# Four stacked graph layers on one core: the third layer's adjacency ring filled by half-units, and a new tile order in the second

## Chip, cores and metric

One core of a Trainium2 chip runs the whole program in one launch. The metric is the device time of that launch in microseconds; before the change its median is 751.55 us over 3 runs (749.23 to 752.75).

## What is computed

The input is a matrix x of 2048 nodes by 256 features and a sparse symmetric adjacency matrix adj of 2048 by 2048. Four graph layers follow each other, and each ends in a residual addition and a layer normalisation:

```python
x = _layernorm(x + _L0_gnn_ref(x, adj, ...), axis=-1)   # normalised adjacency times x, times W
x = _layernorm(x + _L1_gnn_ref(x, adj, ...), axis=-1)   # masked softmax of h @ h.T, times adj, times support
x = _layernorm(x + _L2_gnn_ref(x, adj, adj, ...), axis=-1)
x = _layernorm(x + _L3_gnn_ref(x, adj, ...), axis=-1)   # adj @ (x @ W.T + b)
```

The change touches the second and the third layer. Their cores are:

```python
# second layer (L1)
h = x @ edge_w
e = jnp.where(adj > 0, h @ h.T, NEG_BIG)
combined_att = jax.nn.softmax(x @ node_w, axis=0) * jax.nn.softmax(e, axis=1)
output = adj * combined_att @ (x @ weight) + bias
# third layer (L2)
attn_a = jax.nn.sigmoid(jnp.concatenate([adj_a @ x, x], axis=1) @ Wa.T + ba)   # attn_b alike, with Wb
e = jnp.where(adj_a != 0, jnp.exp(-jax.nn.leaky_relu(s_left[:, None] + s_right[None, :], 0.01)), 0.0)
x_a = e / (jnp.sum(e, axis=1, keepdims=True) + 1e-05) @ h
x_b = adj_b @ (x @ W_gcnb) + b_gcnb
return jax.nn.sigmoid(attn_a * x_a + attn_b * x_b)
```

## The kernel before

Each engine has one instruction list, written out by hand, and semaphores between the lists. Every large product is made from three products of split numbers: a high part that ScalarE copies (`high`), a low part that VectorE subtracts (`low`), and TensorE multiplies high by high, high by low and low by high. So a piece of work passes ScalarE, then VectorE, then TensorE.

**Second layer.** The loop runs over 16 tiles t of 128 rows. `score(t, c)` on TensorE makes the scores of tile t for one of four blocks of 512 columns, in one PSUM bank each (banks 0 to 3); blocks below the diagonal are transposed from kept ones. VectorE's `mask(t, s, c)` adds the mask to a block, moves it to SBUF and takes its maximum. After the fourth, `row_max` takes the row's maximum, ScalarE's `exponent(t, s)` makes the exponentials of the whole tile, and VectorE's `weight_rows` multiplies them by adj in two halves. The sum over columns of tile t - 1 runs beside that, in four quarters g: TensorE's `turn(t - 1, g)` transposes four blocks into bank 4 or 5 (even or odd g), ScalarE's `high` and VectorE's `low` split them, and TensorE's `weigh(t - 1, g)` multiplies them with the support rows. A bank of `turn` is free when the quarter two before has been split. Besides, VectorE's `take_rows(t - 2)` adds the finished rows and takes their variance, `mask_bias(t + 1)` prepares the next mask from adj rows loaded into `ring`; ScalarE's `keep(t, c)` keeps score blocks for later transposes, and `sum_dots(t - 3)` sums products that GpSimd's `multiply` made. `tile(t)` on TensorE and on VectorE and the loop over t on ScalarE are where the orders stand.

**Third layer.** adj transposed is worked in 4 chunks c of 512 columns, and each chunk in 8 halves h of two row tiles (128 by 1024 numbers, 512 KB). The running number is u = 8c + h. Rows 0 to 7 of `ring` hold the raw adj: four halves (`raw_half`). SyncE fills them by units of two halves, 1 MB in one transfer; `load(c, q)` waits until both halves that the unit replaces have been read, by the subtraction that makes the low part (`half_low`) and by the masking (`att_masked`):

```python
sp.wait_ge(half_low, c * NH + 2 * q - 2)
sp.wait_ge(att_masked, c * NH + 2 * q - 2)
```

ScalarE goes by `slot(u)`: `high(u + 3)` copies the raw half to `MH2` and needs the load, `leak(u + 2)` makes the scores of a half, `att_high_half(u)` copies the masked exponentials `EM` to `EH`, `exponent_half(u + 2)` makes the exponentials. VectorE goes, for each u: `masked_half(u)`, `add_z(u - 1)`, `att_low_half(u - 1)`, `adj_low(u + 2)`, and in some slots row work of the chunk before (`low_of`, `copy_rows`, `mix_rows`, `take_rows`, `normalise`). TensorE's `chunk(c)` does adj halves 0 to 2, then `rows(c - 1, j)` between further adj and att halves; `rows_e(c - 1, 0)` needs `TEL`, which VectorE makes in its slot h = 2. The last adj and att halves end the chunk. In the fourth layer the whole of `ring` holds adj, with transfers of 1 MB that the change leaves alone.

Of the kernel before, what the change touches and what calls it, by code (L numbers as in the profile page):

```python
# [16 lines left out]
P = 128  # L17
# [86 lines left out]
def graph_kernel(nc, T):  # L104
    with ExitStack() as ctx:
# [3 lines left out]
        def sem(name):  # L109
            return ctx.enter_context(nc.semaphore(name))  # L110
# [18 lines left out]

        flat_ring = ring[:, :, :].rearrange("p a b -> p (a b)")  # L130
        adj_units = T["adjT"].rearrange("(q r p) n -> q p r n", r=UJ, p=P)
        adj_rows = T["adj"].rearrange("(t p) n -> t p n", p=P)
        x_rows = T["x"].rearrange("(t p) d -> p t d", p=P)
        out_rows = T["out"].rearrange("(t p) d -> p t d", p=P)
# [556 lines left out]
        def _(pe):  # L691
# [50 lines left out]
            def tile(t):  # L742
                score(t, 0)
                turn(t - 1, 0)
                score(t, 1)
                score(t, 2)
                turn(t - 1, 1)
                weigh(t - 1, 0)
                score(t, 3)
                turn(t - 1, 2)  # L750
                turn(t - 1, 3)
                weigh(t - 1, 1)
                weigh(t - 1, 2)
                weigh(t - 1, 3)
# [36 lines left out]
        def _(act):  # L791
# [13 lines left out]
            def keep(t, c):  # L805

                if keeps(t, c):
                    act.wait_ge(masked, t * NC + c + 1)
                    b = max(t + 1, c * TC)
                    n = (c * TC + TC - b) * P  # L810
                    at = kept_block(t, b) * P
                    act.activation(ST[:, at:at + n], PS[:, c, CW - n:CW], ACT.Copy).then_inc(kept, 1)
# [9 lines left out]
            for t in range(1, NT - 1):  # L822
                high(t - 1, 0)
                keep(t, 0)
                high(t - 1, 1)
                keep(t, 1)
                if t >= 3:
                    sum_dots(act, t - 3)
                high(t - 1, 2)
                high(t - 1, 3)  # L830
                exponent(t, t % 2)
                keep(t, 2)
                keep(t, 3)
            for g in range(NU):
                high(NT - 2, g)
            exponent(NT - 1, 1)
            sum_dots(act, NT - 4)
            high_half(act, 0, 0)
            high_half(act, 0, 1)
# [43 lines left out]
        def _(v):  # L883
# [71 lines left out]
            def tile(t):  # L955

                s = t % 2
                mask(t, s, 0)
                low(t - 1, 1 - s, 0)
                mask(t, s, 1)  # L960
                mask(t, s, 2)
                low(t - 1, 1 - s, 1)
                mask(t, s, 3)
                row_max(t, s)
                low(t - 1, 1 - s, 2)
                low(t - 1, 1 - s, 3)
                if t >= 2:
                    take_rows(t - 2, s)
                if t < NT - 1:
                    mask_bias(t + 1, 1 - s, (t + 1) // 2)  # L970
                weight_rows(t, s)
                row_scale(t, s)
                if t >= 2:
                    normalise_tile(t - 2, s)
                steps.wait()
# [90 lines left out]
        w2_loaded, w3_loaded = sem("w2_loaded"), sem("w3_loaded")  # L1066
        w2_split, w3_split = sem("w2_split"), sem("w3_split")
        low_a, low_e = sem("low_a"), sem("low_e")
        unit_loaded = [sem(f"unit_loaded{i}") for i in range(2)]
        unit3_loaded = [sem(f"unit3_loaded{i}") for i in range(NU)]  # L1070
        high2, features2, high3, features3 = sem("high_2"), sem("features_2"), sem("high_3"), sem("features_3")
        diag_made, left_out, left_copied = sem("diag_made"), sem("left_out"), sem("left_copied")
# [17 lines left out]
        def _(sp):  # L1090
# [7 lines left out]
                    plan.append((Wgcn_raw[:, k, D + g:D + g + 1],  # L1098
                                 T[name][0, k * P:k * P + P].rearrange("(p o) -> p o", o=1)))

            def load(c, q):
                if c == 0 and q < 2:
                    sp.wait_ge(weighted, 2 * (NT - 1 + q))
                else:

                    sp.wait_ge(half_low, c * NH + 2 * q - 2)
                    sp.wait_ge(att_masked, c * NH + 2 * q - 2)
                sp.dma_start(ring[:, UJ * (q % 2):UJ * (q % 2) + UJ, :], adj_units[q, :, :, bass.ds(c * CW, CW)])\
                  .then_inc(unit_loaded[q % 2], 16)

            load(0, 0)
            load(0, 1)
            sp.wait_ge(job_act, len(jobs))
            sp.wait_ge(logits_ready, NT)
            sp.wait_ge(rows_read1, NT)
            load_all(sp, plan, w2_loaded)
            load(0, 2)
            load(0, 3)
            for c in range(1, NC):
                for q in range(NU):  # L1120
                    load(c, q)

            def load3(c, q):

# [39 lines left out]
                inverse_roots(pool, TC, c, var3, roots3)  # L1164

        def high_half(act, c, h):
            act.wait_ge(unit_loaded[(h // 2) % 2], (c * 2 + h // 4) * 16 + 16)
            if c * NH + h >= HS:
                act.wait_ge(adj_done, c * NH + h - HS + 1)
            act.activation(MH2[:, h % HS, :, :], raw_half(h), ACT.Copy).then_inc(half_high, 1)  # L1170
# [41 lines left out]
        def _(act):  # L1212
# [58 lines left out]

            def slot(u):

                if u + 3 < NC * NH:
                    high((u + 3) // NH, (u + 3) % NH)
                else:
                    high3_half(0, u + 3 - NC * NH)
                if u + 2 < NC * NH and u >= 2:
                    leak(act, (u + 2) // NH, (u + 2) % NH)
                if u >= 3:  # L1280
                    att_high_half(act, u // NH, u % NH)
                if u + 2 < NC * NH and u >= 2:
                    exponent_half(act, (u + 2) // NH, (u + 2) % NH)

# [432 lines left out]
```

## Time and profile before

| what | before |
|---|---|
| median of 3 runs | 751.55 us |
| profiled execution | 751.79 us |
| its span | 750.0 us |
| TensorE busy in it | 669.7 us (89%) |
| VectorE busy | 604.7 us (81%) |
| ScalarE busy | 372.0 us (50%) |
| GpSimd busy | 195.3 us (26%) |
| DMA engines busy, mean | 28.7% of the span |

The span is the profiled part of one execution; the execution itself takes 1.8 us more. TensorE's matmuls overlap each other, so a matmul's duration is longer than its share of the time: from start to start 12 matmuls of 512 columns take 2.80 us.

### The profile page before, as it was taken

To read this page: it belongs to the slowest core of one execution; us is meant where nothing else is said; L and a number is where in the kernel's file an instruction comes from. 1 tells how busy PE (TensorE), PEld (TensorE's weight loads), DVE (VectorE), ACT (ScalarE), POOL (GpSimd) and SP (SyncE) were. 2 spreads that over 40 slices of the span, in tenths; PEclk is the share of its full clock that TensorE was granted. 3 is DMA by queue.
4 is the path that set the end of the run, shared out by engine and by line. 5 is a ranking of instruction groups with operands and counts; after the bars stand their busy time and mean duration, and the time that the engine had idled before them with its cause. 6 is when DMAs were issued, how large, how long until landed. Compare 5 with 4: busy or idle time off the path is not lost.

```text
span 750.0 us, 10547 instructions
## 1 busy us (share of the span) xinstructions
PE 669.7 (89%) x3952; PEld 585.7 (78%) x3952; DVE 604.7 (81%) x1072; ACT 372.0 (50%) x603; POOL 195.3 (26%) x176
## 2 busy tenths in 40 slices
PE   6589799999899999998886969997998999799994
PEld 5579799988798989887764747886886887688883
DVE  4787967989778788988979868898898888876683
ACT  2234344534355656464577567675575543334330
POOL 4751680124023333433376000001001004600000
PEclk9799899999999999999999988998999999899998
DMA  9972004000311222223122311211311344354501
GB/s 317 380 283 79 1 1 155 1 1 1 113 57 60 110 65 105 91 79 113 57 91 59 112 57 60 108 58 58 111 57 56 113 168 134 108 173 154 182 13 45
DMA packets 36226, 74.74 MB, mean 100 GB/s; under 512 B 2768, under 2 KB 9552, under 8 KB 34128
## 3 DMA queue, kind: packets, MB, share of 16 engines
q1 hardware_dynamic: 36176, 74.07, 28.7%
q8 instruction: 32, 0.52, 0.3%
q14 instruction: 18, 0.15, 0.1%
HBM read 71.96 MB, written 2.10 MB: 99 GB/s over the span
## 4 chain that ended last, share of the span: by engine, by line
PE 32%; DVE 29%; ACT 7%; DMA 6%; issue 6%; POOL 2%; POOLq 0%; DVEq 0%; ACTq 0%; SPq 0%
PE PS L1439 8%; DMA ring<-adjT 6%; PE PS L156 6%; PE PS L707 5%; PE PS L736 4%; PE PS L170 4%; DVE ring L919 3%; DVE EM L1481 3%; DVE WL L910 3%; DVE EL L1489 2%; PE PS L724 2%; DVE bias_m L894 2%; ACT ring L1191 2%; PE PS L424 2%; DVE ML L1150 2%
## 5 line engine op out<-in xcount | busy, mean ns | idle before, releaser
L197 POOL TENSOR_TENSOR rstd<-rstd,mhalf 128x4 f32<-128x4 f32 x12 | 15.4, 1281 | 346.2 <-DVE rstd L192 346.2
L736 PE MATMUL PS<-UH,WH 128*128 128x256 f32 x256 | 76.2, 297 | 7.5 <-DVE WL L910 7.4
L424 PE MATMUL PS<-UH,MH 128*128 128x256 f32 x256 | 75.6, 295 | 7.6 <-DVE ML L481 7.6
L1150 DVE TENSOR_TENSOR ML<-ring,MH 128x1024 fp32r<-128x1024 f32 x54 | 65.9, 1221 | 18.0 <-ACT MH L1234 17.4
L802 ACT ACTIVATE WH<-PS 128x512 fp32r<-128x512 f32 x64 | 36.6, 597 | 78.1 <-PE PS L724 78.1
L424 PE MATMUL PS<-UH,ML 128*128 128x256 f32 x256 | 74.1, 289 | 0.0
L424 PE MATMUL PS<-UL,MH 128*128 128x256 f32 x256 | 74.1, 289 | 0.0
L736 PE MATMUL PS<-UL,WH 128*128 128x256 f32 x256 | 73.6, 287 | 0.0
L736 PE MATMUL PS<-UH,WL 128*128 128x256 f32 x256 | 73.6, 287 | 0.0
L156 PE MATMUL PS<-EH,UH 128*128 128x512 f32 x128 | 55.7, 435 | 7.9 <-DVE EL L1489 7.9
L899 DVE CUSTOM_DVE_ANT_0 ring<-PS,bias_m 128x512 f32<-128x512 f32 x64 | 42.7, 685 | 23.8 <-PE PS L707 17.5
L1234 ACT ACTIVATE MH<-ring 128x1024 fp32r<-128x1024 f32 x32 | 33.9, 1060 | 55.8 <-PE PS L1439 45.4
L1170 ACT ACTIVATE MH<-ring 128x1024 fp32r<-128x1024 f32 x32 | 33.6, 1052 | 56.5 <-DMA ring<-adjT 56.2
L1489 DVE TENSOR_TENSOR EL<-EM,EH 128x1024 fp32r<-128x1024 f32 x32 | 39.6, 1237 | 27.2 <-ACT EH L1205 27.2
L867 POOL TENSOR_TENSOR row_dots<-X,GW 128x256 f32<-128x256 f32 x64 | 50.6, 823 | 38.7 <-DVE X L944 35.1
L156 PE MATMUL PS<-MH,UH 128*128 128x512 f32 x128 | 51.9, 406 | 6.9 <-DVE ML L1150 4.8
L424 PEld LDWEIGHTS PS<-UH,MH 128*128 128x128 f32 x256 | 50.9, 199 | 8.9 <-issue 8.6
L736 PEld LDWEIGHTS PS<-UH,WH 128*128 128x128 f32 x256 | 50.1, 196 | 9.2 <-issue 9.2
L351 ACT ACTIVATE MH<-A,dis 128x512 fp32r<-128x512 f32 x48 | 34.7, 723 | 45.2 <-PE PS L424 45.2
L1439 PE MATMUL PS<-MH,UH 128*128 128x512 f32 x128 | 52.6, 411 | 4.0 <-DVE UL L1180 3.9
L156 PE MATMUL PS<-EH,UL 128*128 128x512 f32 x128 | 52.6, 411 | 0.0
L156 PE MATMUL PS<-EL,UH 128*128 128x512 f32 x128 | 52.5, 410 | 0.0
(190 smaller groups left out, 2049.0 us busy)
## 6 DMA issues: line engine op xcount, KB each, us to landing
ring<-adjT SPq DMA_DIRECT2D x36, 1024.0 KB, 5.1
ring<-adj SPq DMA_DIRECT2D x16, 1024.0 KB, 4.7
A<-adjT SPq DMA_DIRECT2D x12, 1024.0 KB, 14.3
X<-x SPq DMA_DIRECT2D x4, 512.0 KB, 11.3
out<-X SPq DMA_DIRECT2D x4, 512.0 KB, 5.2
bias<-b SPq DMA_DIRECT2D x3, 128.0 KB, 4.8
A<-W_saT SPq DMA_DIRECT2D x1, 256.0 KB, 3.3
W0T_sb<-W0T SPq DMA_DIRECT2D x1, 256.0 KB, 3.7
```

Of the source, the lines that this page charges most:

```text
L156: last = pe.matmul(PS[:, bank + k, :], u[:, jt, fc], m, start=(jt == 0 and n == 0), stop=(jt == NT - 1 and n == 2))
L351: act.activation(MH[:, n % SLOTS0, :], A[c][:, t, :], ACT.Copy, scale=dis[:, t:t + 1]).then_inc(high0, 1)
L424: last = pe.matmul(PS[:, 2 * c + i // 2, (i % 2) * D:(i % 2) * D + D], m[:, n % SLOTS0, cols], u[:, t, :], start=False, stop=(t == NT - 1 ...
L707: last = pe.matmul(PS[:, c, off:], a[:, k, rows], b[:, k, cols], start=(k == 0 and n == 0), stop=(k == DK - 1 and n == 2))
L736: last = pe.matmul(PS[:, 6 + t % 2, 0:D], w[:, jt, :], u[:, jt, :], start=(jt == 0 and n == 0), stop=(jt == NT - 1 and n == 2))
L802: act.activation(WH[:, UJ * g:UJ * g + UJ, :].rearrange("p t i -> p (t i)"), PS[:, 4 + g % 2, :], ACT.Copy).then_inc(turned_high, 1)
L867: pool.tensor_tensor(row_dots[:, g, :], X[:, t, :], GW[:, g, :], ALU.mult).then_inc(multiplied, 1)
L899: v.tensor_tensor_reduce(S[:, s, cols], PS[:, c, :], bias_m[:, cols], 1.0, -3.0e38, ALU.add, ALU.max, mx[:, s, c:c + 1]).then_inc(masked, 1)
L1150: eng.tensor_tensor(ML2[:, h % HS, :, :], raw, MH2[:, h % HS, :, :].bitcast(F32), ALU.subtract).then_inc(half_low, 1)
L1234: act.activation(MH2[:, h % HS, :, :], ring[:, HJ * h:HJ * h + HJ, :], ACT.Copy)\
L1439: last = pe.matmul(PS[:, c * 2 + k, :], u[:, jt, fc], m[:, h % HS, r, :], start=(jt == 0 and n == 0), stop=(jt == NT - 1 and n == 2))
L1489: v.tensor_tensor(EL[:, h % HS, :, :], EM[:, h % 2, :, :], EH[:, h % HS, :, :].bitcast(F32), ALU.subtract).then_inc(att_low, 1)
```

## The change

It has two parts. In the third layer, SyncE loads each half by itself (512 KB) as soon as the half that it replaces has been read; each slot of the ring has its own semaphore. ScalarE's slot does `leak` and `att_high_half` ahead of `high`, and `exponent_half` after it. In the second layer, TensorE does the fourth score block ahead of the first quarter of the sum, and the third `turn` ahead of it too; ScalarE does the exponential ahead of the last `high`, and `sum_dots` last; VectorE does the last `low` after `take_rows` and `mask_bias`. All instructions other than the loads stay the same in number and size.

```diff
@@ second layer, TensorE, tile(t)
                 score(t, 2)
                 turn(t - 1, 1)
-                weigh(t - 1, 0)
                 score(t, 3)
                 turn(t - 1, 2)
+                weigh(t - 1, 0)
                 turn(t - 1, 3)
@@ second layer, ScalarE
                 keep(t, 1)
+                high(t - 1, 2)
+                exponent(t, t % 2)
+                high(t - 1, 3)
+                keep(t, 2)
+                keep(t, 3)
                 if t >= 3:
                     sum_dots(act, t - 3)
-                high(t - 1, 2)
-                high(t - 1, 3)
-                exponent(t, t % 2)
-                keep(t, 2)
-                keep(t, 3)
-            for g in range(NU):
+            for g in range(3):
                 high(NT - 2, g)
             exponent(NT - 1, 1)
+            high(NT - 2, 3)
             sum_dots(act, NT - 4)
@@ second layer, VectorE, tile(t)
                 low(t - 1, 1 - s, 2)
-                low(t - 1, 1 - s, 3)
                 if t >= 2:
                     take_rows(t - 2, s)
                 if t < NT - 1:
                     mask_bias(t + 1, 1 - s, (t + 1) // 2)
+                low(t - 1, 1 - s, 3)
                 weight_rows(t, s)
@@ third layer, SyncE
-            def load(c, q):
-                if c == 0 and q < 2:
-                    sp.wait_ge(weighted, 2 * (NT - 1 + q))
+            def load(c, h):
+                u = c * NH + h
+                if u < HS:
+                    sp.wait_ge(weighted, 2 * (NT - 1 + h // 2))
                 else:
-                    sp.wait_ge(half_low, c * NH + 2 * q - 2)
-                    sp.wait_ge(att_masked, c * NH + 2 * q - 2)
-                sp.dma_start(ring[:, UJ * (q % 2):UJ * (q % 2) + UJ, :], adj_units[q, :, :, bass.ds(c * CW, CW)])\
-                  .then_inc(unit_loaded[q % 2], 16)
+                    sp.wait_ge(half_low, u - HS + 1)
+                    sp.wait_ge(att_masked, u - HS + 1)
+                sp.dma_start(raw_half(h), adj_halves[h, :, :, c * CW:c * CW + CW]).then_inc(half_loaded[h % HS], 16)
@@ third layer, ScalarE
         def high_half(act, c, h):
-            act.wait_ge(unit_loaded[(h // 2) % 2], (c * 2 + h // 4) * 16 + 16)
+            act.wait_ge(half_loaded[h % HS], (c * 2 + h // HS) * 16 + 16)
@@
             def slot(u):
+                if u + 2 < NC * NH and u >= 2:
+                    leak(act, (u + 2) // NH, (u + 2) % NH)
+                if u >= 3:
+                    att_high_half(act, u // NH, u % NH)
                 if u + 3 < NC * NH:
                     high((u + 3) // NH, (u + 3) % NH)
                 else:
                     high3_half(0, u + 3 - NC * NH)
-                if u + 2 < NC * NH and u >= 2:
-                    leak(act, (u + 2) // NH, (u + 2) % NH)
-                if u >= 3:
-                    att_high_half(act, u // NH, u % NH)
                 if u + 2 < NC * NH and u >= 2:
                     exponent_half(act, (u + 2) // NH, (u + 2) % NH)
```

The loops that call `load` run over 8 halves instead of 4 units; HS is 4 and NH is 8.

## Rows read from the trace of the kernel before

**Rows 1.** The page: busy time, share of the span and instructions, by engine.

```profile
PE 669.7 (89%) x3952; PEld 585.7 (78%) x3952; DVE 604.7 (81%) x1072; ACT 372.0 (50%) x603; POOL 195.3 (26%) x176
```

**Rows 2.** Windows, second layer's tiles and third layer: length, busy of each engine, clock, DMA.

```profile
215.00:386.00 171.00, 157.17 (x1181) 146.30 (x1180) 143.34 (x324) 94.92 (x224) 62.31 (x73) 0.99 0.24 87
386.00:627.00 241.00, 215.81 (x969) 173.80 (x967) 208.37 (x285) 153.06 (x206) 28.18 (x16) 0.95 0.27 87
```

**Rows 3.** Waits from 214.78 to 361 us: total, times, longest.

```profile
DVE ring L899 <- PE PS L707: 14.6, 10, 1.5
...
PE PS L736 <- DVE WL L910: 4.6, 6, 1.1
```

**Rows 4.** Windows by tile, 11 of them, the last two and the sum.

```profile
337.31:349.14 11.83, 10.42 (x86) 9.94 (x85) 10.29 (x25) 6.20 (x15) 4.28 (x6) 1.00 0.25 90
349.14:360.90 11.76, 10.34 (x88) 9.90 (x87) 10.29 (x25) 6.02 (x15) 4.28 (x6) 1.00 0.25 91
sum 133.48, PE 124.89 PEld 116.13 DVE 113.59 ACT 73.78 POOL 47.17; mean PE 11.35 PEld 10.56 DVE 10.33 ACT 6.71 POOL 4.29
```

**Rows 5.** Timeline of VectorE in one tile: start, duration, instruction, idle time before it.

```profile
308.51 0.69 DVE L899 CUSTOM_DVE_ANT_0 ring<-PS,bias_m 128x512 f32<-128x512 f32 x1 [1.43 <-PE PS L707]
...
312.05 1.22 DVE L894 TENSOR_SCALAR bias_m<-ring 128x2048 f32<-128x2048 f32 x1
```

**Rows 6.** Timeline of TensorE, same tile: first matmul of `weigh`, first of `score(t, 3)`.

```profile
305.41 0.35 PE L736 MATMUL PS<-UH,WH 128*128 128x256 f32 x1 [0.56 <-DVE WL L910]
...
306.92 0.40 PE L707 MATMUL PS<-HH 128*128 128x512 f32 x1
```

**Rows 7.** Timeline of ScalarE, same tile.

```profile
308.95 1.09 ACT L802 ACTIVATE WH<-PS 128x512 fp32r<-128x512 f32 x2 [0.19 <-PE PS L724]
309.92 2.01 ACT L797 ACTIVATE ring<-ring,nmax 128x2048 f32<-128x2048 f32 x1
```

**Rows 8.** Waits from 395 to 610 us, third layer.

```profile
ACT MH L1170 <- DMA ring<-adjT: 56.2, 12, 8.2
DVE EL L1489 <- ACT EH L1205: 27.2, 12, 4.4
```

**Rows 9.** Timeline of TensorE: one matmul of the second layer, five of the third.

```profile
366.94 0.35 PE L736 MATMUL PS<-UH,WH 128*128 128x256 f32 x1 [2.80 <-DVE WL L910]
...
437.94 0.80 PE L156 MATMUL PS<-EH,UH 128*128 128x512 f32 x1 [2.25 <-DVE EL L1489]
...
450.35 0.80 PE L156 MATMUL PS<-EH,UH 128*128 128x512 f32 x1 [4.38 <-DVE EL L1489]
...
465.67 0.39 PE L170 MATMUL PS<-SaH,TEH 128*128 128x256 f32 x1 [1.16 <-DVE TEL L1498]
...
522.30 0.58 PE L170 MATMUL PS<-SaH,TEH 128*128 128x256 f32 x1 [5.01 <-DVE TEL L1498]
...
579.41 0.39 PE L170 MATMUL PS<-SaH,TEH 128*128 128x256 f32 x1 [3.61 <-DVE TEL L1498]
```

**Rows 10.** Windows behind two of TensorE's waits, columns as in rows 2.

```profile
366.94:370.00 3.06, 3.06 (x27) 3.06 (x28) 2.05 (x6) 0.00 (x0) 0.00 (x0) 1.00 0.29 111
450.35:454.40 4.05, 4.05 (x10) 3.22 (x11) 4.05 (x6) 4.05 (x7) 0.00 (x0) 0.50 0.00 0
```

**Rows 11.** DMA issues: size and us from issue to landing.

```profile
ring<-adjT SPq DMA_DIRECT2D x36, 1024.0 KB, 5.1
RE<-W_sa SPq DMA_DIRECT2D x1, 256.0 KB, 2.7
out<-X SPq DMA_DIRECT2D x1, 512.0 KB, 7.6
```

**Rows 12.** Timeline of VectorE and ScalarE in the third layer, three instructions that waited.

```profile
449.07 1.22 DVE L1489 TENSOR_TENSOR EL<-EM,EH 128x1024 fp32r<-128x1024 f32 x1 [2.09 <-ACT EH L1205]
...
515.43 1.06 ACT L1170 ACTIVATE MH<-ring 128x1024 fp32r<-128x1024 f32 x1 [7.93 <-DMA ring<-adjT]
...
518.69 1.23 DVE L1489 TENSOR_TENSOR EL<-EM,EH 128x1024 fp32r<-128x1024 f32 x1 [1.91 <-ACT EH L1205]
```

More of the change, by code:

```diff
@@ L131, in graph_kernel @@
         adj_units = T["adjT"].rearrange("(q r p) n -> q p r n", r=UJ, p=P)
+        adj_halves = T["adjT"].rearrange("(h r p) n -> h p r n", r=HJ, p=P)
         adj_rows = T["adj"].rearrange("(t p) n -> t p n", p=P)
@@ L1068, in graph_kernel @@
         low_a, low_e = sem("low_a"), sem("low_e")
-        unit_loaded = [sem(f"unit_loaded{i}") for i in range(2)]
+        half_loaded = [sem(f"half_loaded{i}") for i in range(HS)]
         unit3_loaded = [sem(f"unit3_loaded{i}") for i in range(NU)]
@@ L1099, in _ @@
                                  T[name][0, k * P:k * P + P].rearrange("(p o) -> p o", o=1)))
-            def load(c, q):
-                if c == 0 and q < 2:
-                    sp.wait_ge(weighted, 2 * (NT - 1 + q))
-                else:
-                    sp.wait_ge(half_low, c * NH + 2 * q - 2)
-                    sp.wait_ge(att_masked, c * NH + 2 * q - 2)
-                sp.dma_start(ring[:, UJ * (q % 2):UJ * (q % 2) + UJ, :], adj_units[q, :, :, bass.ds(c * CW, CW)])\
-                  .then_inc(unit_loaded[q % 2], 16)
-            load(0, 0)
-            load(0, 1)
+            def load(c, h):
+                u = c * NH + h
+                if u < HS:
+                    sp.wait_ge(weighted, 2 * (NT - 1 + h // 2))
+                else:
+                    sp.wait_ge(half_low, u - HS + 1)
+                    sp.wait_ge(att_masked, u - HS + 1)
+                sp.dma_start(raw_half(h), adj_halves[h, :, :, c * CW:c * CW + CW]).then_inc(half_loaded[h % HS], 16)
+            for h in range(HS):
+                load(0, h)
             sp.wait_ge(job_act, len(jobs))
@@ L1116, in _ @@
             load_all(sp, plan, w2_loaded)
-            load(0, 2)
-            load(0, 3)
+            for h in range(HS, NH):
+                load(0, h)
             for c in range(1, NC):
-                for q in range(NU):
-                    load(c, q)
+                for h in range(NH):
+                    load(c, h)
             def load3(c, q):
```

## The prediction

> **What bounds the kernel now.** I read the page first: TensorE is busy for 669.7 of 750.0 us, so at most 80 us of idle time are there to be won, in all four layers [rows 1]. The windows by stretch come next. In the second layer's tiles TensorE is busy for 157.2 of 171 us and in the third layer for 215.8 of 241 us [rows 2]; the change reaches only these two, that is 14 and 25 us of idle time. VectorE is close behind in both (143 and 208 us), so a gap on TensorE can be closed only as far as VectorE allows.
>
> Then the waits, stretch by stretch. In the second layer the largest wait of VectorE is for scores (14.6 us in 10 waits), while TensorE waits little, the most for low parts (4.6 us) [rows 3]. The timeline of one tile shows it: VectorE stands still for 1.43 us ahead of the fourth mask, L899, and is nearly without a gap from there on [rows 5]. TensorE makes those scores only after the first quarter of the sum, which first waits 0.56 us for its low part and then takes 1.51 us, from 305.41 to 306.92 [rows 6]. The fourth mask releases the row maximum, the exponential and the weighted rows, with which the next tile begins: it is on the loop of the tile.
>
> In the third layer ScalarE waits 56.2 us for the ring's loads, in 12 waits, and VectorE waits 27.2 us for ScalarE's `EH`, also in 12 [rows 8]. That is one chain: `high(u + 3)` stands first in ScalarE's slot and waits for its 1 MB; `att_high(u)`, whose input is there, is queued behind it; VectorE is queued behind `att_high(u)`. At 515.43 ScalarE has waited 7.93 us and at 518.69 VectorE 1.91 us [rows 12]. TensorE pays in five places of this layer [rows 9]: 2.25, 4.38, 1.16, 5.01 and 3.61 us.
>
> **Second layer, part by part.** No instruction is added. (a) `score(t, 3)` passes `weigh(t - 1, 0)`. VectorE's idle 1.4 us ahead of the fourth mask goes, and TensorE fills its own wait for the first low part with scores. (b) The exponential passes one `high`, half of the 1.09 us that two of them take, and `sum_dots` [rows 7]. (c) The last `low` waits on VectorE until after `take_rows` and `mask_bias`; the work is the same, its place is later. (d) The adj row of the next tile is wanted about 1.4 us earlier. It is asked for when the weighted rows are done, 2.4 us into a tile (two halves of about 1.2 us), and lands 5.1 us later by the row for 1 MB [rows 11], at 7.5. The mask preparation, 1.22 us, is the last work ahead of the next tile's start [rows 5], so it begins 10.9 us into a tile of 12.1 us; less 1.4 and the 0.6 of a `low` it begins at 8.9. Hidden.
>
> What then bounds a tile is the longer of the two engines. TensorE cannot go below its busy time, 124.89 us over 11 tiles. VectorE cannot go below 10.29 us and about 0.26 us of small waits, say 10.55 us. Only in the last two tiles is TensorE below that (10.42 and 10.34), which adds 0.13 + 0.21 = 0.34. So 133.48 - 124.89 - 0.34 = 8.2 us are won over 11 tiles [rows 4]: little in each of the early ones, where TensorE has nearly no gap, and 1.2 us in the late ones. Ahead of that VectorE's first tile comes forward once by the quarter it no longer waits for, 1.4 us. In the last tile the exponential comes 1.4 us forward, and behind it one `high` of 0.5 us is new: 0.9 us. Together 10.5 us. Bounds: if the rearranged order makes a new bubble of 0.3 us at each change between transposes and products in 13 tiles, 4 us less (6.5); above, VectorE's small waits too could go, 0.26 in the DVE-bound half, 1.5 us more (12).
>
> **Third layer, part by part.** (e) A half is asked for when the same slot's half has been read, four halves back. Its reader `high(u)` is in ScalarE's slot u - 3, now behind `att_high(u - 3)`, so it runs at least one VectorE slot of four instructions (three of 1.14 us from start to start and the masking, 4.55 us) plus one copy (0.95 us) after the request: 5.5 us. Landing: 256 KB took 2.7 us and 1 MB 5.1 us [rows 11], so I take 3.5 us for 512 KB between them, with 2.7 and 5.1 as ends; even 5.1 stays under 5.5, so all 12 waits for loads go but for the first of the fourth layer, whose transfers are unchanged. Twice as many requests on SyncE's queue cost nothing: the layer's weights stand behind the first four, which wait for the same weighted rows as the two units did, and behind the others stand only further loads.
> The Trainium skill (DMA: Bandwidth & Descriptors, Bandwidth) speaks against this part: it wants transfers of at least 1 MiB for three quarters of the peak. By it the halves would move fewer bytes per us; the sum stays, since the DMA engines are busy for 0.27 of this stretch.
> (f) `att_high(u)` no longer stands behind `high(u + 3)`, so VectorE's 27.2 us of idle time on `EH` [rows 8] go, except the one behind `copy_left(3)`, which waits for TensorE. What that is worth is read at TensorE's five waits.
> First chunk, wait at 450.35: the `EL` that ends it waited 2.09 us for `EH` [rows 12], and the `high` of 0.95 us in the slot at 437.94 is now behind it: 3.0 us. Behind this wait TensorE's clock is 0.50 for 4.05 us, ten matmuls [rows 10], that is half speed, the lower of its levels (1.2 GHz): 2.0 us lost. Behind the 2.80 us at 366.94 the clock stayed at 1.00 [rows 9, 10], so I take it that the 1.4 us which are left cost none. The 1.16 us at 465.67 go, as VectorE is by then more than that ahead. First chunk: 3.0 + 2.0 + 1.2 = 6.2 us.
> Second boundary, 522.30: 1.91 us of VectorE's idle time stood in the chain [rows 12], and VectorE enters it further ahead of TensorE, by about 1.6 us, since earlier waits on `EH` have gone as well; more it cannot be ahead, because `copy_rows` waits for TensorE's `rows`. 3.5 of 5.01 us go, 1.5 stay. The clock's dip behind it: again about 1.5 us (2.0 as above, less as some row products are short). 5.0 us.
> Third boundary, 579.41: VectorE is already as far ahead as it can be; only the 1.9 us go, and 1.5 us of clock. 3.4 us.
> Behind that there is no wait worth the name; the stretch ends in TensorE's products. Sum 6.2 + 5.0 + 3.4 = 14.6, taken as 15 since small waits at 442 and 621 are in it. Bounds: if the clock drops all the same behind the 1.5 us that stay, 5 us less (10); if VectorE's waits went entirely and TensorE had none left at both boundaries, 3 us more (18).
>
> **Sum.** 751.8 (profiled execution) - 10.5 - 15 = 726.3 us. The execution lies 0.2 us above the median of the runs, so the same to rounding; I say **726.5 us**. The fourth layer begins from the same kind of state and only moves forward.
>
> **Rivals.**
> 1. *Both parts work as above*: 720 to 733 us. For it: the two waits have plain causes in the order of the lists. Chance 0.78.
> 2. *The halves land as late as the units.* If a load waits in the queue behind the one before, as the 512 KB that took 7.6 us did behind 1 MB [rows 11], 7.6 - 5.5 = 2.1 us of wait return in every half, about what 4 us in every second half is now, and the third layer keeps only what the order of ScalarE's slot gives in the first chunk, 1 us of wait and 2 us of clock. 751.8 - 10.5 - 3 = 738 us. Against it: requests come about one every 4.5 to 5.6 us, so they hardly overlap. Chance 0.08.
> 3. *The second layer is TensorE's alone.* VectorE's idle time then only moves to another place: TensorE's busy time leaves out short bubbles of weight loads. Only TensorE's own waits for low parts go, 4.6 us [rows 3]. 751.8 - 4.6 - 15 = 732 us. Chance 0.09.
> 4. *Slower: the last quarter.* `low(3)` now stands behind the exponential (2.0 us), a copy (0.5 us), `take_rows` and `mask_bias`, and `weigh(t - 1, 3)` waits for it at the tile's end. By the rows the fourth mask ends 1.4 us earlier, near 6.7 us after the tile's start (in the tile shown it starts 3.5 us ahead of the mask preparation, that is at 7.4, and takes 0.7 [rows 5]); exponential and copy end near 9.6, `mask_bias` near 9.9, `low(3)` at 10.6. TensorE reaches the last quarter near 10.3 in a late tile, later in an early one: a wait of 0.3 us, which VectorE's own bound hides. It decides only if `low(3)` came 2.0 us later than that in each of 13 tiles (25.5 / 13); at 2.5 us the kernel takes 758 us. Nothing of that length stands there. Chance 0.03.
> 5. *No change to be told.* The gaps come back elsewhere, for instance in lower clock behind new waits: 751 us. Chance 0.02.
>
> **How the numbers follow.** A measurement of this kernel tells about 0.5% (3.8 us) from no change. Faster holds cases 1 to 3 and leaves 0.95, same 0.02, slower 0.03. The likeliest is 726.5. Its bounds are 751.8 - 12 - 18 = 722 and 751.8 - 6.5 - 10 = 735; rival 2 reaches 738. I widen below to 719 for a TensorE whose clock stays at 1.00 through more of the third layer (0.95 now, rows 2). Range 719 to 738, which leaves out about 0.17.
>
> **What the profile after would show.** Second layer: VectorE's wait L899 for scores below 4 us, tiles of about 12.2 us early and 10.6 us late; wrong if TensorE's waits for `WL` grow beyond 0.5 us per tile. Third layer: 512 KB loads landing in about 3.5 us; ScalarE's waits for `ring<-adjT` in single figures instead of 56.2; VectorE's waits for `EH` down to one of 4 to 7 us; TensorE's waits near 1.5 us at both boundaries and the clock at 1.00 behind them. The prediction fails if those boundary waits stay at 3 us or more, if loads are still waited for, or if the clock falls as often as now.

## The result: faster, at the predicted time, with two terms off in opposite directions

The changed kernel takes 724.9 us (median of 4 runs, 722.8 to 726.69) against 751.87 us before (4 runs): a ratio of 0.9646, 95% interval 0.9605 to 0.9687. The profiled execution has a span of 724.6 us, 25.4 us less than before; the forecast's sum was 25.5 us. But of these the second layer gave 14.0 us where 10.5 were forecast, and the third 11.4 us where 15 were.

The page after, its first lines (as [rows 1]):

```profile
span 724.6 us, 10577 instructions
...
PE 663.5 (92%) x3952; PEld 584.0 (81%) x3952; DVE 604.1 (83%) x1072; ACT 373.4 (52%) x603; POOL 194.2 (27%) x176
```

TensorE has the same 3952 matmuls and is busy for 6.2 us less. In all that follows "busy" counts some of the cost of waiting too: ahead of a wait a matmul no longer overlaps with the next one, and behind a wait or at the lower clock it lasts longer.

To see where the time went, both executions are cut at the same instructions: the weighting of tile 3 and that of tile 14 in the second layer (VectorE's L919 before, L921 after), TensorE's first product of the third layer, and its `rows_e(c, 0)` at the three chunk boundaries and at the end. First the windows of the kernel before; columns are as in [rows 2].

```profile
227.42:360.90 133.48, 124.89 (x945) 116.13 (x944) 113.59 (x255) 73.78 (x175) 47.17 (x56) 1.00 0.25 88
360.90:389.82 28.92, 22.37 (x159) 19.90 (x158) 22.98 (x52) 17.16 (x36) 14.82 (x16) 0.94 0.21 74
389.82:465.67 75.85, 61.52 (x237) 46.96 (x237) 62.87 (x63) 53.80 (x81) 15.25 (x9) 0.91 0.25 78
465.67:522.30 56.63, 51.62 (x248) 42.70 (x248) 50.55 (x78) 35.98 (x47) 1.98 (x1) 0.98 0.22 75
522.30:579.41 57.11, 53.50 (x248) 44.31 (x248) 50.73 (x78) 36.10 (x47) 1.97 (x1) 0.96 0.23 74
579.41:626.13 46.72, 45.78 (x218) 37.73 (x218) 40.80 (x67) 22.97 (x30) 5.17 (x2) 0.96 0.40 136
626.13:750.00 123.87, 110.25 (x524) 90.49 (x524) 85.81 (x162) 38.80 (x43) 19.61 (x10) 0.95 0.34 114
```

The same cuts in the kernel after:

```profile
227.13:348.75 121.62, 121.43 (x946) 116.35 (x944) 113.67 (x254) 73.55 (x180) 47.10 (x55) 1.00 0.27 96
348.75:375.84 27.09, 22.20 (x167) 19.76 (x168) 22.78 (x52) 18.61 (x42) 13.44 (x15) 1.00 0.23 79
375.84:446.15 70.31, 60.38 (x237) 46.18 (x237) 62.62 (x63) 54.37 (x82) 15.27 (x9) 0.93 0.29 92
446.15:499.40 53.25, 51.63 (x249) 42.69 (x249) 50.47 (x78) 38.63 (x49) 1.98 (x1) 1.00 0.23 80
499.40:554.19 54.79, 53.19 (x249) 43.85 (x249) 50.55 (x78) 37.10 (x47) 1.96 (x1) 0.97 0.23 77
554.19:600.71 46.52, 45.75 (x219) 37.73 (x219) 40.72 (x67) 20.45 (x26) 5.17 (x2) 0.96 0.39 125
600.71:724.60 123.89, 110.11 (x524) 90.39 (x524) 85.79 (x162) 38.80 (x43) 19.58 (x10) 0.95 0.34 114
```

| stretch | before | after | won | forecast |
|---|---|---|---|---|
| up to tile 3 | 227.42 | 227.13 | 0.3 | 1.4 |
| 11 tiles | 133.48 | 121.62 | 11.9 | 8.2 |
| last tile and passage to the third layer | 28.92 | 27.09 | 1.8 | 0.9 |
| third layer, first chunk | 75.85 | 70.31 | 5.5 | 6.2 |
| up to the second boundary | 56.63 | 53.25 | 3.4 | 3.5 |
| up to the third boundary | 57.11 | 54.79 | 2.3 | 3.4 |
| last piece | 46.72 | 46.52 | 0.2 | 1.5 to 1.9 |
| behind it | 123.87 | 123.89 | 0.0 | 0 |

The forecast gave each boundary a sum, 5.0 and 3.4 us, of the wait ahead of it and 1.5 us of clock behind it. A stretch here ends with the wait, so the clock's 1.5 us stand one row lower: 3.5, then 1.5 + 1.9, then 1.5 and up to 0.4 for small waits.

**In the tiles** VectorE hardly waits any more: of the 14.6 us for scores [rows 3] 2.8 are left, and its rows of the last three tiles show no bracket, that is no idle time, at all. These are its rows from the weighting of tile 13 to that of tile 14, 10.27 us; the fourth mask at 344.37 follows the second `low` at once, and the exponential's result is there when the last `low` is done.

```profile
338.48 2.35 DVE L921 TENSOR_TENSOR ring<-ring 128x1024 f32<-128x1024 f32 x2
...
343.77 0.69 DVE L912 TENSOR_TENSOR WL<-PS,WH 128x512 fp32r<-128x512 f32 x1
344.37 0.68 DVE L901 CUSTOM_DVE_ANT_0 ring<-PS,bias_m 128x512 f32<-128x512 f32 x1
...
347.02 1.22 DVE L896 TENSOR_SCALAR bias_m<-ring 128x2048 f32<-128x2048 f32 x1
348.15 0.68 DVE L912 TENSOR_TENSOR WL<-PS,WH 128x512 fp32r<-128x512 f32 x1
348.75 1.22 DVE L921 TENSOR_TENSOR ring<-ring 128x1024 f32<-128x1024 f32 x1
```

**In the third layer** the waits of [rows 8] have turned. These are the waits of the kernel after from 375 to 602 us: ScalarE waits for TensorE and VectorE, not for loads of the third layer (the 7.5 us are the two transfers of 1 MB for the fourth), and VectorE's one wait for `EH` is 7.0 us long.

```profile
ACT MH L1172 <- PE PS L157: 14.1, 11, 1.7
ACT EH L1207 <- DVE EM L1483: 12.6, 8, 2.8
...
ACT sleft L1211 <- PE PS L1338: 11.1, 1, 11.1
...
ACT MH L1236 <- DMA ring<-adjT: 7.5, 2, 4.4
DVE EL L1491 <- ACT EH L1207: 7.0, 1, 7.0
```

TensorE's waits there, from its timeline after; they answer to [rows 9]:

```profile
423.84 0.50 PE L157 MATMUL PS<-EH,UH 128*128 128x512 f32 x1 [1.32 <-DVE EL L1491]
...
428.80 0.66 PE L157 MATMUL PS<-EH,UH 128*128 128x512 f32 x1 [1.89 <-DVE EL L1491]
...
434.06 0.50 PE L157 MATMUL PS<-EH,UH 128*128 128x512 f32 x1 [0.66 <-DVE EL L1491]
...
499.40 0.39 PE L171 MATMUL PS<-SaH,TEH 128*128 128x256 f32 x1 [1.62 <-DVE TEL L1500]
...
554.19 0.38 PE L171 MATMUL PS<-SaH,TEH 128*128 128x256 f32 x1 [1.60 <-DVE TEL L1500]
```

The two boundary waits are 1.62 and 1.60 us, where 1.5 were forecast. The DMA view after has the halves landing in 3.6 us (3.5 forecast):

```profile
ring<-adjT SPq DMA_DIRECT2D x32, 512.0 KB, 3.6
```

### The profile page after: what moved, and what is told of

It is laid out like the page before. It is cut to its first block, busy times and chain, and to the rows that moved or that the text cites. A ratio compares the mean times of both kernels' runs of the same rounds, so it can differ in the third digit from the quotient of the medians.

```text
span 724.6 us, 10577 instructions
## 1 busy us (share of the span) xinstructions
PE 663.5 (92%) x3952; PEld 584.0 (81%) x3952; DVE 604.1 (83%) x1072; ACT 373.4 (52%) x603; POOL 194.2 (27%) x176
## 4 chain that ended last, share of the span: by engine, by line
PE 46%; DVE 26%; issue 5%; ACT 2%; POOL 2%; POOLq 0%; DVEq 0%; ACTq 0%
PE PS L157 13%; PE PS L737 8%; PE PS L1441 8%; PE PS L171 6%; PE PS L708 5%; PE PS L725 3%; DVE EL L1491 2%; DVE EM L1483 2%; DVE Zacc L1555 2%; DVE ring L901 2%; DVE ring L921 2%; PE PS L425 2%; DVE WL L912 2%; DVE stats L185 1%; DVE X L204 1%
## 5 line engine op out<-in xcount | busy, mean ns | idle before, releaser
L1236 ACT ACTIVATE MH<-ring 128x1024 fp32r<-128x1024 f32 x32 | 33.9, 1060 | 54.5 <-PE PS L1441 45.3
L912 DVE TENSOR_TENSOR WL<-PS,WH 128x512 fp32r<-128x512 f32 x64 | 43.8, 687 | 10.8 <-ACT WH L803 10.7
L425 PEld LDWEIGHTS PS<-UL,MH 128*128 128x128 f32 x256 | 51.6, 202 | 0.3
L1441 PE MATMUL PS<-ML,UH 128*128 128x512 f32 x128 | 51.8, 405 | 0.0
L425 PEld LDWEIGHTS PS<-UH,ML 128*128 128x128 f32 x256 | 51.4, 201 | 0.0
```

Of the source, the lines that this page charges most:

```text
L425: last = pe.matmul(PS[:, 2 * c + i // 2, (i % 2) * D:(i % 2) * D + D], m[:, n % SLOTS0, cols], u[:, t, :], start=False, stop=(t == NT - 1 ...
L912: v.tensor_tensor(WL[:, w, :].rearrange("p t i -> p (t i)"), PS[:, 4 + g % 2, :], WH[:, w, :].rearrange("p t i -> p (t i)").bitcast(F32), ...
L1236: act.activation(MH2[:, h % HS, :, :], ring[:, HJ * h:HJ * h + HJ, :], ACT.Copy)\
L1441: last = pe.matmul(PS[:, c * 2 + k, :], u[:, jt, fc], m[:, h % HS, r, :], start=(jt == 0 and n == 0), stop=(jt == NT - 1 and n == 2))
```

## The experiments

Twelve kernels ran, four on one chip at a time, each group beside the kernel before on its own chip (medians there 754.9, 754.1 and 754.8 us). Ratios are to that. The table also gives two lengths from each profiled execution, cut as above: the 11 tiles, and the third layer from TensorE's first product to the last `rows_e(3, 0)`. These tell single microseconds apart, where a ratio's interval is 3 us wide to each side. The diffs are excerpts, some with several calls on one line.

| kernel | median us | ratio (95%) | 11 tiles | third layer |
|---|---|---|---|---|
| before | 751.87 | 1 | 133.48 | 236.31 |
| after | 724.9 | 0.9646 (0.9605 to 0.9687) | 121.62 | 224.87 |
| second_only | 738.82 | 0.9779 (0.9727 to 0.9831) | 121.61 | 238.52 |
| halves_only | 729.27 | 0.9652 (0.9612 to 0.9692) | 121.62 | 228.14 |
| order_only | 725.34 | 0.9602 (0.9565 to 0.9638) | 121.62 | 224.54 |
| pe_order_only | 736.09 | 0.9745 (0.9705 to 0.9786) | 131.31 | 224.56 |
| low3_first | 746.08 | 0.9898 (0.9868 to 0.9929) | 138.27 | 224.87 |
| lists_only | 744.99 | 0.9880 (0.9853 to 0.9908) | 137.15 | 222.94 |
| rows_late | 720.61 | 0.9565 (0.9536 to 0.9594) | 121.62 | 218.48 |
| left_early | 717.42 | 0.9514 (0.9487 to 0.9542) | 121.62 | 216.17 |
| both_moves | 714.36 | 0.9480 (0.9445 to 0.9514) | 121.62 | 212.03 |
| both_units | 714.11 | 0.9460 (0.9427 to 0.9493) | 121.61 | 212.12 |
| three_moves | 715.01 | 0.9478 (0.9447 to 0.9509) | 121.62 | 212.06 |
| four_moves | 713.33 | 0.9459 (0.9430 to 0.9488) | 121.62 | 211.43 |

### The third layer: loads or order?

**second_only**: the changed kernel with the third layer as before (loads of 1 MB, `high` first in the slot).

> The changed kernel with the third layer put back: loads of 1 MB units and ScalarE's slot in its old order; the second layer keeps its new order. If the parts add as the two traces say (13.9 us won up to the third layer's first product, 11.4 us in the third layer), this gives 751.9 - 14 = 738 us and VectorE waits again some 27 us for EH. Rival, that the forecast's split was right (10.5 and 15 us) and the third layer's share is hidden by something else: 741 us.

738.8 us; the third layer takes 238.5 us, 13.7 more than after, with 56.3 us of ScalarE's waits for loads and 26.9 us of VectorE's for `EH`. The part that is the third layer's is shown.

**halves_only**: loads by halves, the slot's old order:

```diff
             def slot(u):
-                leak(u + 2); att_high_half(u)
                 high(u + 3)
+                leak(u + 2); att_high_half(u)
                 exponent_half(u + 2)
```

> The changed kernel with ScalarE's slot in its old order (high first), loads by halves kept. If the loads are what counted, it is as fast as the changed kernel, 725 us. My theory: no waits for loads are left, but in the first chunk att_high is again behind one high (0.95 us), and high itself waits for TensorE's adj halves, so 1 to 3.5 us slower, 726 to 728.5 us. If the order is what counted, 735 us or more.

The third layer takes 228.1 us, 3.3 more than after: between the theories' ends, as mine had it. The ratios of this kernel and the changed one do not differ; against order_only below, on the same chip, it is 3.9 us slower (727.1 to 731.2 us against 724.1 to 726.8). ScalarE now waits 41.8 us for TensorE (the slots of `MH2`) with `att_high` behind it, and VectorE 11.5 us for `EH`.

**order_only**: the slot's new order, loads of 1 MB units:

```diff
-                    sp.wait_ge(half_low, u - HS + 1)
-                    sp.wait_ge(att_masked, u - HS + 1)
+                    sp.wait_ge(half_low, c * NH + 2 * q - 2)
+                    sp.wait_ge(att_masked, c * NH + 2 * q - 2)
```

(The transfer and its semaphore are those of the kernel before, too.)

> The changed kernel with loads of 1 MB units, the slot's new order kept. Rival 2 of the prediction says that without early loads only 3 of the third layer's microseconds stay: 733 us or more. The theory that the queueing of att_high behind a load was the harm, not the late load: ScalarE still waits for loads (over 30 us), but VectorE's waits for EH stay near those of the changed kernel and the time is 725 to 727 us.

725.3 us, and 224.5 us in the third layer: as fast as the changed kernel. Yet ScalarE still waits for its loads in 12 places, in the waits of this kernel:

```profile
ACT MH L1172 <- DMA ring<-adjT: 27.5, 12, 4.0
```

So 27.5 us of waiting for transfers cost nothing once only `high` and the exponential two slots ahead stand behind them. That the clock did not merely hide a cost is shown by pe_order_only below: it loads by halves, its clock fell at the same places in the third layer, and it takes 224.56 us there against 224.54. The mechanism was the queueing behind a late load, not the late load. Rival 2 of the prediction, by which the order alone keeps 3 us, is refuted, and loading by halves, half of the change's title, is worth nothing beside the order; without the order (halves_only) it wins 10.4 of second_only's 238.5 us.

### The second layer: three lists, one order

**pe_order_only**: TensorE's new order, ScalarE's and VectorE's old lists.

```diff
-                low(t - 1, 1 - s, 2); take_rows(t - 2, s); mask_bias(t + 1); low(t - 1, 1 - s, 3)
+                low(t - 1, 1 - s, 2); low(t - 1, 1 - s, 3); take_rows(t - 2, s); mask_bias(t + 1)
```

(ScalarE's list alike: `sum_dots`, both `high`, then the exponential.)

> The changed kernel with the second layer's ScalarE and VectorE lists put back; TensorE's new order kept. If the fourth score block's place is the whole of the gain, within 1 us of the changed kernel (725 us). If the exponential has to pass the last high and the last low too: the last high waits on TensorE's fourth turn, which is now behind the first quarter of the sum, so the exponential and with it the next tile's rows start about 1.5 us later than in the changed kernel; in the late tiles, where VectorE is the bound, that shows: 5 to 12 us slower, 730 to 737 us.

The tiles take 131.3 us: of 11.9 us won only 2.2 are TensorE's order alone. VectorE now waits 15.8 us for `WH`, since `turn(t - 1, 3)` comes later and both `high` and both `low` wait for it ahead of the exponential.

**low3_first**: as after, but with VectorE's `low(t - 1, 3)` directly behind `low(t - 1, 2)` (the diff above, without ScalarE's part).

> The changed kernel with VectorE's last low put back behind the third, ahead of take_rows and mask_bias; ScalarE still does the exponential ahead of the last high. My theory: VectorE then waits for the last high, which ScalarE makes only behind the 2.1 us of the exponential: row maximum, one low of 0.6 us, then some 1.9 us idle in every tile. In the late tiles, where VectorE is the bound, each tile is 1.5 to 2 us longer (10.28 to about 12.1), in the early ones nearly nothing: 8 to 12 us slower than the changed kernel, 734 to 738 us. Rival: the place of low is of no weight, since VectorE has time: 725 us.

Slower than I expected: 746.1 us, 138.3 us in the tiles, which is 4.8 more than before the change. VectorE stands idle for 2 us in each tile, until the `high` behind the exponential is done; its timeline in a late tile:

```profile
348.84 0.68 DVE L912 TENSOR_TENSOR WL<-PS,WH 128x512 fp32r<-128x512 f32 x1
...
351.57 0.69 DVE L912 TENSOR_TENSOR WL<-PS,WH 128x512 fp32r<-128x512 f32 x1 [2.05 <-ACT WH L803]
```

I had left the early tiles out, as bound by TensorE; but there too TensorE waits for the weighted rows of each tile, which come late: 0.8 us in the early tiles and 1.4 in the late ones, 11.8 us in all.

**lists_only**: ScalarE's and VectorE's new lists, TensorE's old order.

```diff
                 turn(t - 1, 1)
-                score(t, 3)
-                turn(t - 1, 2)
                 weigh(t - 1, 0)
+                score(t, 3)
+                turn(t - 1, 2)
                 turn(t - 1, 3)
```

> The changed kernel with TensorE's tile order put back in the second layer; ScalarE's and VectorE's new lists kept. The three orders work only together, says my theory: the fourth scores are 1.5 us late again, and the last low now follows the exponential, so the last quarter of the sum on TensorE waits for it: tiles of 12 us and more, 737 to 745 us. Rival: the lists of ScalarE and VectorE are the whole gain, 725 us.

745.0 us; 137.2 us in the tiles, 3.7 more than before. Both waits are there: VectorE 15.2 us for scores in 13 waits, TensorE 12.9 us for low parts in 14. Of the three lists one alone gives 2 us, these two pairs lose 4 and 5, and all three win 12. The gain is not a sum over the parts of the diff. (The third pair, TensorE's and VectorE's, and the two other lists alone were not run.)

### What TensorE still waited for

**rows_late**: the variance of chunk c - 2 behind `TEL`.

```diff
-                if c >= 2 and h == 0:
+                if c >= 2 and h == 2:
                     take_rows(c - 2)
                     variances(v, chunk_tiles(c - 2), var2)
-                if c >= 2 and h == 1:
+                if c >= 2 and h == 3:
```

> The changed kernel with VectorE's take_rows and variances of chunk c - 2 (5.3 us with normalise) moved from the slots h = 0 and 1 to h = 2 and 3, behind the making of TEL. My theory: TensorE's 1.6 us waits at the two chunk boundaries are VectorE's row work ahead of TEL; they go (3.2 us), and so does the clock's fall behind them where it comes (up to 1.5 us each): 719 to 722 us. Rival: TensorE's wait there is set by ScalarE's copy of the sums (copy_e): no change, 725 us.

720.6 us; the third layer takes 6.4 us less (218.5 against 224.9), and both boundary waits are gone. The waits were 3.2 us together, and TensorE is busy for 3.7 us less, which I put down to the clock; a new wait of 0.7 us near the end takes some back. The boundary waits were VectorE's row work, as the expectation had said. Behind the third layer, though, this kernel takes 126.70 us where the changed one takes 123.89: at the start of the fourth layer TensorE now waits a second time. The wait comes with the moved row work, as left_early, whose third layer ends as early, does not have it:

```profile
621.61 0.77 PE L1441 MATMUL PS<-MH,UH 128*128 128x512 f32 x1 [3.01 <-DVE UL L1182]
```

**left_early**: the products that `copy_left(3)` waits for come two adj halves earlier.

```diff
                 adj(0, h)
-            left_rows(pe, 3)
+                if h == 5:
+                    left_rows(pe, 3)
```

> The changed kernel with TensorE's left_rows(3) moved from behind adj half 7 to behind adj half 5 of the first chunk. My theory: ScalarE's copy_left(3) then no longer holds att_high(5) back by 11 us, VectorE's 7.0 us wait for EH goes, and so do TensorE's waits of 1.3, 1.9 and 0.7 us with one fall of the clock (1.5 us): 5.4 us less, 719.5 us. Rival: VectorE is behind there with its own work (weight splits): TensorE waits as long for EL, 724 to 725 us.

717.4 us, more than expected: 8.7 us less in the third layer. The waits of 1.3, 1.9 and 0.7 us and VectorE's 7.0 are gone. From adj half 4 to the first of the two boundary waits it takes 95.48 us against 102.61, of which 3.9 are the waits; 1.6 us more come in the next piece, which holds the same work:

```profile
490.17:543.40 53.23, 51.63 (x248) 42.70 (x248) 50.46 (x78) 37.00 (x47) 1.96 (x1) 1.00 0.24 80
```

Against 54.79 us at a clock of 0.97 after (499.40 to 554.19 above): here the clock did not fall behind a wait of the same length, 1.60 us. So these 1.6 us may belong to this one execution and not to the move.

**both_moves**: both diffs.

> The changed kernel with both moves, rows_late and left_early. If the two waits are independent of each other the gains add: 714 to 717 us, with no wait of TensorE over 1 us between the fourth adj half and the last att half of the third layer, but for a longer one at the last att half, since the row work of chunk 1 comes later. Rival: VectorE becomes the bound once its waits are gone, and half of it comes back: 719 us.

714.4 us. The gains in the third layer, 6.4 and 8.7, give 12.8 together. TensorE's idle time there adds up (2.7 and 3.9 us less, 6.6 together), its busy time does not (3.7 and 4.8, 6.3 together); what is missing is the clock's share, which rows_late and left_early each had part of. Of rows_late's loss in the fourth layer 1.5 us are left (125.41 against 123.89 us).

**both_units**: both moves with 1 MB units.

> The kernel with both moves (rows_late, left_early), its loads put back to 1 MB units. In the changed kernel the halves were worth nothing beside the slot's order. If that holds where TensorE has hardly a wait left, 714 to 715 us. Rival: with the two moves the late loads become the next bound, since ScalarE's high and exponent then wait for them: 717 us or more.

714.1 us and 212.1 us in the third layer, as both_moves. ScalarE waits 26.8 us for loads there, and TensorE has no wait for it.

**three_moves**: both moves, and for tile 1

```diff
                 high(t - 1, 2)
+                if t == 1:
+                    high(t - 1, 3)
                 exponent(t, t % 2)
-                high(t - 1, 3)
+                if t > 1:
+                    high(t - 1, 3)
```

> The kernel with both moves, and ScalarE's old order (both last copies ahead of the exponential) for tile 1 of the second layer alone, where VectorE's list is the old one. In the trace after, the last low of tile 0 waits 1.77 us there and all of tile 2 starts 1.2 us late. 1.2 us less than with both moves, 713 us; rival, that TensorE's products of tile 0 are the bound there all the same: no change, 714 us.

No change, 715.0 us: my reading was wrong. VectorE's 1.77 us wait is gone, but its next wait for scores is 3.05 us, where it was 1.43 in both_moves: TensorE's products bound this tile, as the rival said. From TensorE's wait ahead of tile 0's sum to tile 2's first scores it takes 8.30 us here and 8.31 in both_moves. In the changed kernel the stretch was 9.33 us for another reason, its clock; before and after, the same 8 turns and 48 products:

```profile
194.19:202.50 8.31, 8.31 (x56) 8.13 (x57) 5.47 (x8) 4.15 (x6) 0.00 (x0) 0.79 0.12 25
```

```profile
194.36:203.69 9.33, 9.33 (x57) 9.33 (x57) 5.47 (x8) 4.04 (x6) 0.00 (x0) 0.68 0.04 5
```

**four_moves**: three_moves, and the split of adj half 4 ahead of other work on ScalarE and VectorE:

```diff
+            high(0, 4)
             split_high(act, 3, normed1, high2)
             sum_dots(act, NT - 1)
             copy_left(act, 2)
-            high(0, 4)
@@
             split_low(v, 2, high2, features2)
+            v.wait_ge(half_low, 4)
+            adj_low(4)
             masked_half(v, 0, 2)
             add_z(0, 1)
             att_low_half(v, 0, 1)
             split_low(v, 3, high2, features2)
-            v.wait_ge(half_low, 4)
-            adj_low(4)
+            v.wait_ge(dots_taken, 4 * NT)
             left_diagonals(v, 3)
```

> As three_moves, with the third layer's half 4 of adj split earlier: ScalarE's high(0, 4) ahead of the last split of the features and of sum_dots, VectorE's low for it ahead of the third masking. TensorE's wait of 4.8 us there goes, but the next adj half then waits about 3.5 us for its low part, because VectorE is busy without a gap: 1.5 to 2 us less, 711 us. Rival: the wait only moves, and the clock falls a second time: no change or 1 us more.

713.3 us, not to be told from three_moves (the intervals overlap); the third layer is 0.6 us shorter. The 4.8 us wait became 0.3, 0.35 and 3.40 us: it moved to the next adj half, as the rival said it might. The four last kernels are all faster than both the kernel before and the changed one, by 5.2 to 5.4%, and by 1.7 to 1.9% (their ratios divided by 0.9646, which was measured on another chip).

## Why the prediction was right, and where it was not

**What bounds, and the two chains.** Right, and shown: the scores' late place in the tile, and `att_high` queued behind `high`'s wait. Both waits went (14.6 to 2.8 us, 27.2 to 7.0 us). Rival 3, by which only 4.6 us are won in the second layer, is refuted by the 14.0.

**(a) to (d), the 11 tiles: the right mechanism, the wrong size, 8.2 for 11.9 us.** The term that failed is the lower bound of a tile: I took TensorE's busy time, 12.29 us in an early tile, as its floor. That tile now takes 12.08 us with the same work, from one weighting to the next:

```profile
227.13:239.21 12.08, 12.08 (x89) 11.23 (x88) 10.57 (x25) 7.21 (x19) 4.29 (x5) 1.00 0.24 88
```

Matmuls overlap, but not across a wait: the last ones ahead of it then count as busy to their end. Before, four transposes ahead of a wait:

```profile
316.35 0.60 PE L724 MATMUL PS<-ident,ring 128*128 128x128 f32 x4
317.48 0.35 PE L736 MATMUL PS<-UH,WH 128*128 128x256 f32 x1 [0.53 <-DVE WL L910]
```

After, the same four, and the next product starts 0.36 us behind their start:

```profile
302.32 0.60 PE L725 MATMUL PS<-ident,ring 128*128 128x128 f32 x4
302.68 0.36 PE L737 MATMUL PS<-UH,WH 128*128 128x256 f32 x1
```

So 0.24 us of this wait's cost stood in the busy time. Over the 11 tiles busy time fell from 124.89 to 121.43 us, where the forecast held it fixed. It is the waits and not the order of the products: low3_first, with the changed kernel's order on TensorE but 14 waits, is busy for 124.83 us there. VectorE's floor was too high too: I kept 0.26 us of small waits for ScalarE's copies, and a late tile is 10.27 us instead of 10.55. Of the 3.7 us missed 0.8 are VectorE's (three tiles of 0.27) and the rest TensorE's. The measured 14.0 us of the second layer lie above the bound of 12 that the forecast gave.

**The first tile, 1.4 us.** Right in size, hidden by the clock: from tile 2's first scores to its weighting it took 12.28 us before and 10.83 after, 1.45 less; ahead of it 1.0 us was lost to a clock of 0.68 instead of 0.79.

**The passage, 0.9 us.** 1.8; and most of it is again the clock. Behind a wait of 1.95 us before and one of 1.38 after the same 56 instructions ran:

```profile
378.44:386.63 8.19, 8.19 (x56) 8.19 (x57) 3.98 (x13) 4.96 (x13) 4.60 (x5) 0.79 0.21 80
```

```profile
365.49:372.14 6.65, 6.65 (x56) 6.65 (x57) 3.72 (x12) 4.71 (x13) 4.43 (x5) 1.00 0.29 101
```

Of these 1.5 us 0.5 may have come back in the wait ahead of the third layer (1.82 us against 1.30). So the order itself won 0.3 to 0.8 us of the 1.8.

**(e), the loads.** Their landing (3.6 us) and that no wait for them is left are right. What the forecast did not see is that this does not matter: order_only has the waits and loses nothing. The rule that the Trainium skill gives (DMA: Bandwidth & Descriptors, Bandwidth), to move at least 1 MiB at a time, would have cost nothing to follow here: both_units, with transfers of 1 MB, is as fast as both_moves; no run here shows a harm from the halves either.

**(f), the order of the slot.** Right in the size of its waits: the three in the first chunk fell by 3.2 us together (3.0 forecast), and 1.62 and 1.60 us are left at the boundaries (1.5), with one long wait for `EH` behind `copy_left(3)`. Not foreseen was that TensorE, no longer held up elsewhere, runs into this one delay three times (1.32, 1.89, 0.66) where it had met it as 2.25, 0.49 and 4.38.

**The clock: the step that failed.** Of 15 us in the third layer 5 were to come from a clock that stays up (2.0, 1.5, 1.5), on the one row behind the 2.80 us wait [rows 9, 10]. TensorE's busy time in the third layer fell by 1.5 us, from 212.43 to 210.95, and I take that, as an estimate, as all the clock gave. In the first chunk 5.5 us are 4.4 of waits (4.2 forecast) and 1.1 of clock (2.0). Of the 3.4 and 2.3 us up to the two boundaries the waits are 3.4 and 2.0, so nearly no clock. The windows behind the 5.01 us wait before and behind the 1.62 us wait after:

```profile
522.30:525.90 3.60, 3.60 (x13) 3.21 (x14) 3.60 (x4) 2.33 (x3) 0.00 (x0) 0.50 0.37 70
```

```profile
499.40:503.00 3.60, 3.60 (x15) 3.07 (x16) 3.60 (x4) 2.92 (x4) 0.00 (x0) 0.68 0.30 108
```

It fell behind both, only less deep. In left_early, behind a wait of 1.60 us at the same place, with the same work ahead of it:

```profile
490.17:493.80 3.63, 3.63 (x20) 3.13 (x21) 3.63 (x4) 2.96 (x4) 0.00 (x0) 1.00 0.30 102
```

Seven kernels have these two boundary waits of 1.60 to 1.62 us. The mean clock behind them was 0.64 to 0.69 in 9 of the 14 cases and 1.00 in 5; behind the four waits of 3.6 and 5.0 us in before and second_only it was 0.72 or 0.50. So a short wait can bring the lower level (1.2 GHz) or not, at the same instruction. What decides it is left open. The trace of before could have warned: behind the wait of 1.95 us at 378.44, shorter than the 2.80, the clock was 0.67.

```profile
378.44:382.00 3.56, 3.56 (x22) 3.56 (x23) 1.15 (x2) 0.61 (x2) 3.45 (x3) 0.67 0.48 184
```

The forecast had this case as its bound ("if the clock drops all the same, 5 us less"), and 3.6 of those 5 us came. Its own sign of being wrong, a clock that falls as often as before, came with it: in the profiled execution it fell behind three of TensorE's waits from 420 us on (1.89, 1.62 and 1.60 us), where it had fallen behind four (2.25, 4.38, 5.01 and 3.61).

A fall need not cost its length either. Behind the wait of 1.89 us after (428.80 above) the clock was 0.53, and the next wait was 0.66 us; in order_only it stayed at 1.00, and the next wait was longer. Both take 5.26 us from the one to the other:

```profile
427.82 0.50 PE L157 MATMUL PS<-EH,UH 128*128 128x512 f32 x1 [1.90 <-DVE EL L1491]
...
433.08 0.50 PE L157 MATMUL PS<-EH,UH 128*128 128x512 f32 x1 [2.20 <-DVE EL L1491]
```

**The sum** was right by luck: 3.5 us too little in the second layer and 3.6 us too much in the third cancel. Rival 4 (the last quarter) did not come: TensorE has no wait for the last `low` in the 11 tiles and one of 0.28 us behind them. But the place of that `low` matters in the other direction: with it ahead of `take_rows` and `mask_bias` (low3_first) the change wins only 1.0% in all.

## What to carry to other kernels

In a list in which each engine takes its work in order, ask of a long wait what is queued behind it, before making the wait shorter: here moving two pieces of work ahead of it won all that it won together with earlier loads. Change the order on all engines of a loop together and judge only the whole: in the tiles here the two pairs of lists that were run were worse than none changed. And do not take an engine's busy time, measured with waits in it, as its floor. Do not count on the clock staying up behind a wait of 1.6 us; count a removed wait at its length, and the clock as a range.

## What the runs showed that was not expected

The same 11 tiles of TensorE work read as 124.89 us busy with one or two short waits per tile (17 in all) and 121.43 us without: about 0.2 us for each wait, beside its length. Copies of the same code take the same 121.61 to 121.62 us in ten kernels, all at a clock of 1.00 there, so such windows tell tenths of a microsecond apart. Whole executions of one kernel differ by 3 us and more, and the longer ones have the lower mean clock in order_only, for one: 724.08 us at 0.971, 726.84 us at 0.963.
